# Four-layer graph network on one core: the order of the opening and of the first adjacency tile

## What was changed

The first two tiles of x are fetched ahead of the two weights. In the opening VectorE adds X before it takes the low halves, and ScalarE's high half waits for that add. The first adjacency tile waits for H block by block instead of for all 26 tiles; VectorE makes the first half of its NZ and LO before it finishes the last tile of the opening. The low parts of layer 1's weights, of the projection EN and of the bias row move from VectorE to GpSimd. The counts of adjacency tiles 0 and 1 stand at their tiles' ends; the later ones stay at the start.

```diff
@@ SyncE
+            xs = x.rearrange("p (t f) -> p t f", t=T)
+            sp.dma_start(X[:, 0:FIRST, :], xs[:, 0:FIRST, :]).then_inc(x_in[0], 16)
             sp.dma_start(R[:, T - 4:T - 2, :], neigh_w...).then_inc(w0_in, 16)
             sp.dma_start(R[:, T - 2:T, :], lin_wt[F:2 * F, :]...).then_inc(w0_in, 16)
-            xs = x.rearrange("p (t f) -> p t f", t=T)
-            sp.dma_start(X[:, 0:FIRST, :], xs[:, 0:FIRST, :]).then_inc(x_in[0], 16)
@@ GpSimd
             tiles(pool, norm0, TAIL, 2)
+            pool.wait_ge(brow_hi, 1)
+            nc.gpsimd.tensor_tensor(BROW[32:64, :], BIAS[32:64, :], BROW[32:64, :].bitcast(F32),
+                                    ALU.subtract).then_inc(brow_ready, 1)
+            pool.wait_ge(brow_ready, 1)
+            pool.wait_ge(w_hi, 3)
+            nc.gpsimd.tensor_tensor(WLO[:, :, :], W[:, :, :], WHI[:, :, :].bitcast(F32), ALU.subtract).then_inc(w0_lo, 1)
+            nc.gpsimd.tensor_tensor(ENCUT[:, :, 1, :], EN[:, :, :], ENCUT[:, :, 0, :].bitcast(F32),
+                                    ALU.subtract).then_inc(w0_lo, 1)
@@ ScalarE
             def keep0(k):
-                act.wait_ge(dense0_done, k.t + 1)
+                act.wait_ge(x0_added, k.t + 1)
...
             tiles(act, step0, TAIL, 2, lambda: hi(LAYER0, first, 0))
+            hi(LAYER0, first, 1)
             keep0(LAST)
-            hi(LAYER0, first, 1)
@@ VectorE
+            def add0(k):
+                dve.wait_ge(dense0_done, k.t + 1)
+                dve.wait_ge(row0_ready, k.t + 1)
+                nc.vector.tensor_tensor(X[:, k.t, :], pden[k.s][:, F:2 * F], X[:, k.t, :], ALU.add).then_inc(x0_added, 1)
+
             def keep0(k):
                 dve.wait_ge(h0_hi, k.t + 1)
                 nc.vector.tensor_tensor(lo_of(k.t), pden[k.s][:, 0:F], ...).then_inc(h0_lo, 1)
-                dve.wait_ge(row0_ready, k.t + 1)
-                nc.vector.tensor_tensor(X[:, k.t, :], pden[k.s][:, F:2 * F], X[:, k.t, :], ALU.add).then_inc(x0_added, 1)
 
             def step0(k):
+                if beyond(k.t):
+                    add0(k.prev())
                 if k.before(T - 1):
                     turned0(k.next())
+                if beyond(k.t):
+                    keep0(k.prev())
                 if k.before(T - AHEAD):
                     stats0(Tile(k.u + AHEAD // 2, k.s))
-                if beyond(k.t):
-                    keep0(k.prev())
                 if k.before(T - AHEAD):
                     moments0(Tile(k.u + AHEAD // 2, k.s))
...
             tiles(dve, step0, TAIL, 2)
+            positive(LAYER0, first, 0)
+            lo(LAYER0, first, 0)
+            add0(LAST)
             keep0(LAST)
-            for q in range(2):
-                positive(LAYER0, first, q)
-                lo(LAYER0, first, q)
-            dve.wait_ge(brow_hi, 1)
-            nc.vector.tensor_tensor(BROW[32:64, :], ...).then_inc(brow_ready, 1)
-            dve.wait_ge(w_hi, 2)
-            nc.vector.tensor_tensor(ENCUT[:, :, 1, :], ...).then_inc(w_lo, 1)
-            weights_lo(LAYER0)
+            positive(LAYER0, first, 1)
+            lo(LAYER0, first, 1)
@@ TensorE
                 def cut_is_there(j):
-                    if p and isinstance(k.t, int) and k.t == 0:
-                        pe.wait_ge(*low_parts(p, q * HB + j))
+                    if isinstance(k.t, int) and k.t == 0:
+                        pe.wait_ge(*(low_parts(p, q * HB + j) if p else (h0_lo, q * HB + j + 1)))
...
             tiles(pe, step0, TAIL, 2)
-            pe.wait_ge(h0_lo, T)
-            pe.wait_ge(x0_added, T)
             pe.wait_ge(ones_set, 2)
-            pe.wait_ge(const_in, 96)
...
-                    if p == LAYER0 and beyond(k.t):
+                    if p == LAYER0 and beyond(k.t - 1):
                         count(p, k)
                     part(p, k, 0, False, {5: over_sum} if into_layer1 else {})
                     part(p, k, 0, True)
-                    if p == LAYER0 and not beyond(k.t):
-                        count(p, k)
...
                     part(p, k, 1, True)
+                    if p == LAYER0 and not beyond(k.t - 1):
+                        if not beyond(k.t):
+                            pe.wait_ge(x0_added, T)
+                        count(p, k)
```

More of the change, by code:

```diff
@@ L233, in build @@
         pool_set, ones_set, ident_set = sem("pool_set"), sem("ones_set"), sem("ident_set")
-        wc_done, w_hi, w_lo = sem("wc_done"), sem("w_hi"), sem("w_lo")
+        wc_done, w_hi, w_lo, w0_lo = sem("wc_done"), sem("w_hi"), sem("w_lo"), sem("w0_lo")
         st0_done, mv0_done, ve0_done, nm0_done, rstd0_done, nmr0_done = (
@@ L398, in build @@
         }
-        cuts_of = {LAYER0: 4, LAYER1: 4, LAYER2: 5, LAYER3A: 6, LAYER3B: 7}
+        cuts_of = {LAYER2: 3, LAYER3A: 4, LAYER3B: 5}
         def par_count(p):
@@ L1110, in cut_some @@
                         cut_h(p, j)
-            cuts = [2]
+            cuts = [3]
             def weights_lo(p):
-                if p in (LAYER0, LAYER2, LAYER3A, LAYER3B):
+                if p in (LAYER2, LAYER3A, LAYER3B):
                     cuts[0] += 1
                     dve.wait_ge(w_hi, cuts[0])
-                    whole, high, low = (W, WHI[:, :, :], WLO) if p == LAYER0 else (WONE, *WONE_CUT)
-                    nc.vector.tensor_tensor(low[:, :, :], whole[:, :, :], high.bitcast(F32), ALU.subtract).then_inc(w_lo, 1)
+                    high, low = WONE_CUT
+                    nc.vector.tensor_tensor(low[:, :, :], WONE[:, :, :], high.bitcast(F32), ALU.subtract).then_inc(w_lo, 1)
                 dve.wait_ge(par_in, par_count(p))
@@ L1179, in _ @@
             tiles(dve, step0, TAIL, 2)
+            positive(LAYER0, first, 0)
+            lo(LAYER0, first, 0)
+            add0(LAST)
             keep0(LAST)
-            for q in range(2):
-                positive(LAYER0, first, q)
-                lo(LAYER0, first, q)
-            dve.wait_ge(brow_hi, 1)
-            nc.vector.tensor_tensor(BROW[32:64, :], BIAS[32:64, :], BROW[32:64, :].bitcast(F32),
-                                    ALU.subtract).then_inc(brow_ready, 1)
-            dve.wait_ge(w_hi, 2)
-            nc.vector.tensor_tensor(ENCUT[:, :, 1, :], EN[:, :, :], ENCUT[:, :, 0, :].bitcast(F32),
-                                    ALU.subtract).then_inc(w_lo, 1)
-            weights_lo(LAYER0)
+            positive(LAYER0, first, 1)
+            lo(LAYER0, first, 1)
             def flagged():
@@ L1526, in dense_a @@
                     pe.wait_ge(htlo_ready, 2 * k.u + s.stop)
-                    pe.wait_ge(w_lo, cuts_of[p])
+                    pe.wait_ge(w0_lo, 1)
                     for b in range(C):
@@ L1533, in dense_a @@
                 pe.wait_ge(htlo_ready, n + 1)
-                pe.wait_ge(w_lo, cuts_of[p])
                 pe.wait_ge(dense_kept, n)
+                if p == LAYER1:
+                    pe.wait_ge(w0_lo, 2)
+                else:
+                    pe.wait_ge(w_lo, cuts_of[p])
                 if p == LAYER1:
```

## The program it belongs to

```python
# layer 0
h = jnp.maximum(_layernorm(x), 0.0)
hn = h @ neigh_W.T
deg = adj.sum(axis=1, keepdims=True) + 1.0
x = x + jnp.concatenate([h, adj @ hn / deg], axis=-1) @ lin_W.T
# layer 1: sim = tanh(adj * adj) where adj > 0, the 700 largest of a row kept
h = jnp.maximum(_layernorm(x), 0.0)
x = x + relu(new_adj @ (jnp.tanh(h @ W_proj + b_proj) @ W_gcn) + b_gcn)
# layers 2 and 3 follow
```

## Where the time went without the edit

| what | us |
|---|---|
| median of 3 runs | 2265.84 (2265.5 to 2266.84) |
| profiled execution, its own time | 2271.43 |
| span of the profile | 2269.6 |
| TensorE busy (matmul) | 2232.8 (98%) |
| VectorE busy | 1706.8 (75%) |
| ScalarE busy | 880.3 (39%) |
| GpSimd busy | 299.0 (13%) |

### Profiler output for the unedited kernel

One profiled execution on the slowest core, in us unless ns is written; L12 is line 12 of the kernel. 1 busy time (PEld: TensorE's weight loads), 2 busy tenths in 40 slices (PEclk: granted clock), 3 DMA queues, 4 the chain that ended last, 5 costly groups with the idle time before them and its releaser, 6 DMA issues.

```text
span 2269.6 us, 42752 instructions
## 1 busy us (share of the span) xinstructions
PE 2232.8 (98%) x13749; PEld 1974.2 (87%) x13749; DVE 1706.8 (75%) x3450; ACT 880.3 (39%) x1148; POOL 299.0 (13%) x360
## 2 busy tenths in 40 slices
PE   8999999999999999999999999999999999999998
PEld 6899998999988888888888888888888888888887
DVE  6787878988876666666668666677777777778877
ACT  5444446777720000000003444444444444443332
POOL 5000002655500000000000000000000000002221
PEclk9999999999999999999999999999999999999999
DMA  3444443555410000000102554555555454556664
GB/s 139 145 150 150 150 150 111 177 166 179 136 49 19 10 19 10 19 19 10 70 0 78 182 174 162 192 168 179 165 166 181 162 173 161 177 170 218 219 210 135
DMA packets 63148, 292.25 MB, mean 129 GB/s; under 512 B 7296, under 2 KB 20704, under 8 KB 62944
## 3 DMA queue, kind: packets, MB, share of 16 engines
q1 hardware_dynamic: 52928, 282.09, 37.9%
q10 hardware_dynamic: 10144, 9.31, 1.3%
HBM read 284.56 MB, written 6.82 MB: 128 GB/s over the span
## 4 chain that ended last, share of the span: by engine, by line
PE 89%; DVE 3%; DMA 2%; issue 2%; ACT 1%; DVEq 0%; ACTq 0%; POOL 0%; POOLq 0%
PE bank L1422 29%; PE bank L1453 25%; PE bank L1464 19%; PE bank L1449 7%; PE bank L1450 7%; DMA adj_top<-X 2%; DVE LO L968 1%; PE bank L1511 1%; PE bank L1485 0%; ACT H L689 0%; PE bank L1540 0%; DVE RAW L960 0%; PE bank L1542 0%; DVE HTLO L1058 0%; PE bank L1475 0%
## 5 line engine op out<-in xcount | busy, mean ns | idle before, releaser
L1422 PE MATMUL bank<-EHI,H 128*128 128x512 f32 x1664 | 523.1, 395 | 2.7 <-DVE ACC L1281 2.2
L1281 DVE SCALAR_TENSOR_TENSOR ACC<-bank,NODE,ACC 128x256 f32<-128x256 f32 x806 | 352.2, 479 | 179.1 <-PE bank L1422 164.3
L1422 PEld LDWEIGHTS bank<-EHI,H 128*128 128x128 f32 x1664 | 313.4, 188 | 77.7 <-issue 2.6
L562 POOL TENSOR_TENSOR RSTD<-VE,HALF 128x1 f32 (+1 forms) x130 | 126.8, 976 | 1807.2 <-DVE VE L1014 1807.2
L1464 PE MATMUL bank<-H,LO 128*128 128x256 f32 (+1 forms) x2704 | 361.3, 284 | 0.0
L1464 PEld LDWEIGHTS bank<-H,LO 128*128 128x128 f32 x2704 | 340.3, 189 | 4.9
L596 ACT ACTIVATE HI<-RAW 128x1664 fp32r<-128x1664 f32 x156 | 248.7, 1595 | 230.9 <-PE bank L1453 134.4
L1453 PE MATMUL bank<-LOW_HIGH,HI 128*128 128x512 f32 x1352 | 333.3, 395 | 1.0 <-DVE LOW_HIGH L1103 1.0
L1453 PE MATMUL bank<-H,HI 128*128 128x512 f32 x1352 | 332.5, 395 | 0.7 <-DVE H L1103 0.7
L1449 PE MATMUL bank<-H,HI 128*128 128x258 f32 (+1 forms) x1326 | 327.7, 287 | 1.8 <-DVE H L1150 1.3
L1422 PE MATMUL bank<-ELO,H 128*128 128x512 f32 x832 | 328.2, 395 | 0.0
(11 more groups left out here) (180 smaller groups left out, 2556.5 us busy)
## 6 DMA issues: line engine op xcount, KB each, us to landing
RAW<-in_adjb SPq DMA_DIRECT2D x156, 832.0 KB, 4.5
RAWX<-in_adjb SPq DMA_DIRECT2D x52, 832.0 KB, 4.5
RAWY<-in_adjb SPq DMA_DIRECT2D x52, 832.0 KB, 4.6
RAWZ<-in_adjb SPq DMA_DIRECT2D x52, 832.0 KB, 4.5
EW<-in_e_w SPq DMA_DIRECT2D x16, 512.0 KB, 3.4
adj_top<-X ACTq DMA_DIRECT2D x26, 128.0 KB, 5.7
XL<-adj_top SPq DMA_DIRECT2D x26, 128.0 KB, 4.2
out<-XL ACTq DMA_DIRECT2D x26, 128.0 KB, 2.4
```

What stands on the lines that cost most here:

```text
L562: nc.gpsimd.tensor_tensor(column(RSTD, k.t), column(VE, k.t), HALF[:, 0:1], ALU.pow).then_inc(rstd_done, 1)
L1281: nc.vector.scalar_tensor_tensor(out=ACC[:, t, :], in0=source, scalar=column(NODE[:, t, :], 2 * i + k), in1=ACC[:, t, :], op0=ALU.mult, op ...
L1422: mm = nc.tensor.matmul(psum, lhs(l, a), rhs(r, a), start=a == 0 and i == 0, stop=a == C - 1 and i == 2)
```

## On the chip

Run time stayed within half a per cent, up by 0.38%.

| | before | after |
|---|---|---|
| median, us | 2265.74 | 2274.2 |
| profiled execution, its own time, us | 2271.43 | 2275.3 |
| span of that profile, us | 2269.6 | 2273.4 |

The change made the kernel slower: the ratio is 1.0038, 95% interval 1.0027 to 1.0049, about 8.6 us (6.1 to 11.1).

What follows compares the result with a forecast made beforehand. The prediction took TensorE to set the end from the opening's last dense product on, with later layers only shifting. Its terms, 1 + 0.4 + 2.8 = 4.2 us, gave 2261.6 us, range 2257.5 to 2265.0 us.

Steps and rivals of the forecast that it cites:

- The bound: From the opening's last dense product on, TensorE sets the end; savings count only as far as TensorE gets earlier.
- The loop's ring: Opening loop, 16 tiles at 1.88 us each: new series of operations estimated at 1.8 us; 1 us credited in all.
- The earlier first rows: Start of the opening: the first rows of x arrive earlier, credited with 0.4 us.
- The first adjacency tiles: After the opening: TensorE waits of 1.31 and 2.70 us and slow products go; 4 us less 1.2 us, 2.8 us gained.
- the non-zero pass between two counts: Second adjacency tile's end: new TensorE wait while VectorE writes the non-zero buffer both counts use, 1.89 us.
- worst case: New wait drops TensorE's clock, weights late, GpSimd's splits delay first norm, loop longer: 2267.5 us; slower by over 0.2%, chance 0.05.
- The strongest way to slower: Lower TensorE clock, late weights, first norm held up by GpSimd's splits, loop's added hop: 2267.5 us; slower by over 0.2%, chance 0.05.

## Review

### Why the forecast was wrong

The forecast was a gain of 4.2 us, from 2265.8 to 2261.6 us; the kernel became about 8.6 us slower (2274.2 us, ratio 1.0038, interval 1.0027 to 1.0049). **The main cause is the new order of VectorE's work in the opening loop** (the add to X first, ScalarE's high half waiting for it, the statistics only behind the low half): 16 tiles took 38.0 us instead of 30.3 us. Put alone on the kernel before, that order cost as much as the whole change (2274.59 us, ratio 1.0041, the loop 38.0 us).

**The bound.** That TensorE sets the end, so that a delay there carries through to it, was right: the delay of 8.7 us at the third adjacency tile is the measured loss, and in the four other kernels that were run the two agreed within 1 us.

**The loop's ring, credited with 1 us; the step that failed.** The forecast saw that the add, ScalarE's high half, the low half, statistics and moments would now follow one another, and put them at 1.8 us a tile, a little under the 1.88 us before. They take 2.38 us. The durations were right, the sum left out what lies between them. From add to add the shortest turns are 2.10 us: 0.42 add, 0.14 to ScalarE's start, 0.38 high half, 0.18 back, 0.35 and 0.45 until the operations behind the low half and the statistics start, 0.18 to the next add. The two handovers, 0.32 us, are what the sum lacked; the other 0.28 us of the mean are gaps ahead of VectorE's moments and of its next add, longest at the loop's end, once in four tiles (0.50 us in one turn). Before, these existed too, but VectorE took the statistics while ScalarE worked, and the add between statistics and moments. With the statistics alone moved into the gap, the add still first, the loop fell to 30.5 us and the kernel to 2268.13 us: the cause was the length of the series with the statistics behind that wait; the high half's wait for the add by itself left the loop as long as before (30.3 us). TensorE felt it where the forecast had not looked: the row that it turns next stands in ScalarE's queue behind the waiting high half (4.8 and 1.6 us of waits in 30 us).

**The earlier first rows, 0.4 us.** The first two tiles of x, fetched ahead of the weights, reached VectorE at 3.88 us instead of 6.12 us, but the third tile's product started at 17.40 us against 17.21 us. This does not size the term: with the loop's old order the same point came at 16.88 us, with the new order and no earlier rows at 17.99 us, so the earlier rows may have brought the 0.4 us and the new order taken them back; but two traces whose code is the same up to there (the change, and the change with the weights loaded earlier) have 17.40 and 16.97 us.

**The first adjacency tiles, 2.8 us gained; it was a loss of 1.0 us in the profile.** The forecast named the right waits: the non-zero pass between two counts (2 us forecast, 2.09 us measured), the second layer's weights coming late, and the late norm of the first row. It took 1.2 us for the last two together; they were 1.61 and 0.91 us. The reduced clock, which it counted as gone and kept for its worst case, came back behind the wait for the weights and cost 1.55 us. The Trainium skill, "TensorE: Matmul & The Clock Gate", section "Part 1: The HAM clock gate", gives the engine two clocks, 1.2 and 2.4 GHz; the trace agrees, with a granted clock of 1.00 before this wait and 0.50 at its lowest after. So 6.2 us of new stalls stand against 5.6 us of old ones (1.31, 2.70 and, measured the same way, 1.54 us of slow products, which the forecast had put at 1.9 us); the remaining 0.4 us of the 1.0 us was not traced. They also replace one another: with the weights loaded earlier the 1.61 us were gone, the wait for the row grew from 0.91 to 2.58 us, and the time did not move (ratio 1.0040). With the loop's order put back the rest of the change alone took 2270.0 us, 1.0019 (1.0007 to 1.0031) of the time before: a loss, where a gain was forecast. The two losses do not add up (about 4 us without the new order, about 9 us with nothing else, 8.6 us together): in the profiles the first adjacency tiles took 33.9 us behind the old loop and 31.6 us behind the new one, which is 2.3 us of it. Of these, 1.1 us are longer waits (5.7 against 4.6 us in all) and 1.2 us a second stretch at the lower clock. The intervals are wide enough for the rest.

**The strongest way to slower.** The forecast's list of what could make the kernel slower named the loop's added hop last of four causes and ended at 2267.5 us. It should have stood first: it was paid 16 times, the others once.

**Open.** Which of the three new waits at the first adjacency tiles would have to go for a gain to appear was not settled; GpSimd's splits put back on VectorE, and the counts put back where they were, were not tried.

### What to carry to other kernels

When an operation is made to wait for another engine inside a loop, add up the whole ring from start to start as the trace of the old kernel spaces the same operations, handovers and loop ends included (0.14 and 0.18 us a handover, 0.5 us of issue at a loop's end here), and not the durations. Put into the gap what depends on neither side: moving one statistics operation brought back 5.9 of 8.6 us. A wait removed at the start of a stage is worth something only as far as the next engine's queue is ready; list all engines' next needs before crediting it.

### What the runs showed of the hardware

A plain subtraction slowed down beside GpSimd's work. VectorE's low part took 1.88 us before and 2.75 us while GpSimd made the weight splits; timeline after:

```profile
79.65 2.36 POOL L540 TENSOR_TENSOR WLO<-W,WHI 128x1024 fp32r<-128x1024 f32 x1 [4.17 <-ACT WHI L740]
81.02 2.75 DVE L976 TENSOR_TENSOR LO<-RAWX,HI 128x1664 fp32r<-128x1664 f32 x1 [2.85 <-ACT HI L604]
81.97 1.97 POOL L541 TENSOR_TENSOR ENCUT<-EN,ENCUT 128x64 fp32r<-128x64 f32 x1
```

With the weights loaded earlier, a low part took 2.43 us, the split behind it 3.93 us instead of 2.36 us, and a non-zero pass 3.22 us instead of 1.02 us; timeline of that run:

```profile
72.75 2.32 POOL L536 TENSOR_TENSOR BROW<-BIAS,BROW 32x256 fp32r<-32x256 f32 x1 [11.96 <-ACT BROW L787]
74.40 2.43 DVE L976 TENSOR_TENSOR LO<-RAW,HI 128x1664 fp32r<-128x1664 f32 x1
75.16 3.93 POOL L540 TENSOR_TENSOR WLO<-W,WHI 128x1024 fp32r<-128x1024 f32 x1
76.75 3.22 DVE L956 TENSOR_SCALAR NZ<-RAWX 128x1664 bf16<-128x1664 f32 x1
```

The rows overlap, but their ends are those of operations that ran one after the other. A low part of 1.88 us begun when GpSimd's split ended (82.01 us) would end at 83.89 us; it ended at 83.77 us. In the run with the weights earlier, each of the three later rows, begun at the end of the row above it with the duration that it has alone (1.88, 2.36 and 1.02 us), would end at 76.95, 79.19 and 80.11 us; they ended at 76.83, 79.09 and 79.97 us.

The Trainium skill, "SBUF — State Buffer", section "Who interferes with whom", says that a VectorE instruction with two SBUF inputs contends with a GpSimd instruction that reads SBUF, and that such contention is an exclusive lock. For the subtractions the runs agree, within 0.14 us at each end, though GpSimd's rows are rough. The sentence on two inputs does not cover the non-zero pass, which reads one; its wait is what the row shows.

A wait of about 2.1 us ahead of the third adjacency tile was followed by the lower clock when the weights came early (granted clock 0.66 in the 5 us behind it) and not in the profile of the change, where the tile's count and first high half took 3.53 us against 5.06 us. With the loop's old order (5.04 us) and with the statistics moved into the gap (4.94 us) it did follow.

GpSimd's first power in the adjacency tiles, on the way to the first row's norm, took 2.82 us and the later ones 0.55 us, in the traces of all six kernels. Before, TensorE did not wait for that row. In the changed kernel its wait for it, 0.91 us, is shorter than these 2.27 us, so that it would hardly have stood with a power of 0.55 us; that was not tried. Timeline after:

```profile
87.58 2.82 POOL L570 TENSOR_TENSOR RSTD<-VE,HALF 128x1 f32<-128x1 f32 x1 [3.63 <-DVE VE L1022]
98.34 0.55 POOL L570 TENSOR_TENSOR RSTD<-VE,HALF 128x1 f32<-128x1 f32 x1 [7.95 <-DVE VE L1022]
```
